# Weight casts moved from VectorE to GpSimd, and weight loads moved within the attention loop

## The diff under test

`load_weight_cols` gets an argument for the engine that casts, and returns the semaphore along with its value. In phase 2, and for the first two slices of the output projection, the cast is issued on GpSimd; the loads of phase 1 and of phase 3 stay on VectorE. In the attention loop the load of the next slice is emitted at step 6 instead of step 2, and that of the next value slice, once for each key/value head, at step 12 instead of 5.

```diff
-def load_weight_cols(p, ns, dram_slice, wbuf, n_rows, wb_free, alt=False):
+def load_weight_cols(p, ns, dram_slice, wbuf, n_rows, wb_free, alt=False,
+                     conv_eng="vector"):
...
-        out = p.op("vector",
+        csem = ns.S_G if conv_eng == "gpsimd" else ns.S_V
+        out = p.op(conv_eng,
                    lambda e, o=wbuf[:, c0 * 128:(c0 + nch) * 128], i=stg[:, 0:rows]:
-                   e.tensor_copy(o, i), waits=w, inc=ns.S_V)
-        setattr(ns, freekey, (ns.S_V, out))
+                   e.tensor_copy(o, i), waits=w, inc=csem)
+        setattr(ns, freekey, (csem, out))
         done += rows
-    return out
+    return (csem, out)
...
         cval = load_weight_cols(p, ns, dram[:, col0:col0 + 128], ns.wb[sel], E,
-                                ns.wb_free[sel])
+                                ns.wb_free[sel], conv_eng="gpsimd")
...
-                if n == min(2, len(allg) - 1):
+                if n == min(6, len(allg) - 1):
                     if g + 1 < GQ:
...
-                if n == min(5, len(allg)) and g == GQ - 1 and h + 1 < HKV:
+                if n == min(12, len(allg)) and g == GQ - 1 and h + 1 < HKV:
...
         cval = load_weight_cols(p, ns, ns.woT[:, eb * 128:(eb + 1) * 128],
-                                ns.wb[sel], E, ns.wb_free[sel])
+                                ns.wb[sel], E, ns.wb_free[sel],
+                                conv_eng="gpsimd")
```

More of the change, by code:

```diff
@@ L402, in emit_phase1 @@
         for tc in range(TCH):
-            w = [(S_V, acat_c), (S_V, v_scE)] if (c == 0 and tc == 0) else ()
+            w = [acat_c, (S_V, v_scE)] if (c == 0 and tc == 0) else ()
             t_low = p.op("tensor", lambda e, c=c, tc=tc, st=(c == 0), sp=(c == NEC - 1):
@@ L444, in proj @@
                 if c == 0 and tc == tcs[0]:
-                    w = [(S_V, conv_val), ns.psm_free] + list(extra)
+                    w = [conv_val, ns.psm_free] + list(extra)
                 lastv = p.op("tensor", lambda e, c=c, tc=tc, wb=wb_,
@@ L820, in emit_phase3 @@
                 if c == 0 and tc == 0:
-                    w = [(S_V, wo_c[eb])]
+                    w = [wo_c[eb]]
                     if eb == 0:
```

## The program it belongs to

```python
xn = _layernorm(x)
q = rope((xn @ Wq.T) as 32 heads); k = rope((xn @ Wk.T) as 8 heads)
v = (xn @ Wv.T) as 8 heads
attn = softmax(where(causal, q @ k.T / sqrt(128), min))      # 4 query heads share a k, v
s = (attn @ v) as (T, E) @ Wo.T
scores = 8 * softmax(xn @ Wr.T + br)
low = einsum('bsd,hrd->bshr', xn, A)                         # 8 experts of rank 16
g = silu(2 * einsum('bshr,hor,bsh->bso', low, B, scores))
out = x + s * g
```

## Baseline

| | before |
|---|---|
| median of 3 runs | 4620.26 us (4603.64 to 5093.66) |
| profiled execution, its own time | 4605.52 us |
| its span, slowest core (the cores: 4559.9 to 4603.9) | 4603.9 us |
| PE (TensorE matmul) busy | 3474.5 us, 75% |
| PEld (TensorE weight load) busy | 1694.8 us, 37% |
| DVE (VectorE) busy | 1034.9 us, 22% |
| ACT (ScalarE) busy | 1129.4 us, 25% |
| POOL (GpSimd) busy | 417.7 us, 9% |

### Profiler output for the unedited kernel

One profiled execution on the slowest core, in us unless ns is written; L12 is line 12 of the kernel. 1 busy time (PEld: TensorE's weight loads), 2 busy tenths in 40 slices (PEclk: granted clock), 3 DMA queues, 4 the chain that ended last, 5 costly groups with the idle time before them and its releaser, 6 DMA issues. The chain is left out here.

```text
span 4603.9 us, 50488 instructions; the slowest of 8 cores (4559.9 to 4603.9 us)
## 1 busy us (share of the span) xinstructions
PE 3474.5 (75%) x17444; PEld 1694.8 (37%) x17444; DVE 1034.9 (22%) x2388; ACT 1129.4 (25%) x1843; POOL 417.7 (9%) x645
## 2 busy tenths in 40 slices
PE   2444687787788697787878778778875888888888
PEld 1222243443334343343433434333332333333333
DVE  3442222122222222222222222212211111111111
ACT  2442023322413314323322422332340000000000
POOL 0000001000100101101000100100110111111111
PEclk9999788898898898898898888889887999999999
DMA  3331201111110201111020111111044433433432
GB/s 111 94 99 47 63 25 44 44 39 34 56 37 28 61 22 47 42 42 44 26 60 24 46 54 29 44 44 39 27 159 132 134 123 112 144 110 114 143 110 74
DMA packets 368612, 313.90 MB, mean 68 GB/s; under 512 B 9960, under 2 KB 337904, under 8 KB 359408
## 3 DMA queue, kind: packets, MB, share of 16 engines
q1 hardware_dynamic: 354544, 260.33, 20.0%
q10 hardware_dynamic: 13824, 50.34, 2.7%
HBM read 260.31 MB, written 50.33 MB: 67 GB/s over the span
## 5 line engine op out<-in xcount | busy, mean ns | idle before, releaser
L448 PE MATMUL ps_main<-big,wb 128*128 128x512 bf16 x6144 | 1370.8, 386 | 31.6 <-ACT qk_raw L463 18.7
L828 PE MATMUL ps_W<-big,wb 128*128 128x512 bf16 x4096 | 936.7, 393 | 126.6 <-DVE outb L841 126.6
L448 PEld LDWEIGHTS ps_main<-big,wb 128*128 128x128 bf16 x6144 | 606.6, 99 | 781.3 <-issue 85.6
L660 ACT ACTIVATE pT<-ps_main,sml 128x1024 bf16<-128x1024 f32 (+1 forms) x640 | 671.1, 1075 | 266.8 <-PE ps_main L637 210.5
L828 PEld LDWEIGHTS ps_W<-big,wb 128*128 128x128 bf16 x4096 | 410.1, 101 | 653.4 <-issue 205.8
L671 POOL TENSOR_TENSOR pT<-pT,cm_b 128x128 bf16<-128x128 bf16 x512 | 259.8, 531 | 3176.6 <-ACT pT L660 3175.6
L696 PE MATMUL ps_ctx<-vT_b,pT 128*128 128x129 bf16 x4352 | 453.7, 247 | 117.3 <-POOL pT L671 53.6
L204 DVE CAST wb<-stB 128x2048 bf16<-128x2048 f32 x132 | 162.6, 1231 | 1503.0 <-PE ps_W L828 889.4
L637 PE MATMUL ps_main<-q_b,k_b 128*128 128x512 bf16 x1280 | 451.2, 439 | 60.7 <-ACT qk_raw L463 30.5
L696 PEld LDWEIGHTS ps_ctx<-vT_b,pT 128*128 128x128 bf16 x4352 | 350.8, 112 | 355.4 <-issue 291.4
L493 PE MATMUL ps_ctx<-id_f,ctok 128*128 128x128 f32 x512 | 144.4, 344 | 393.1 <-ACT ctok L719 389.1
(11 more groups left out here) (66 smaller groups left out, 1116.7 us busy)
## 6 DMA issues: line engine op xcount, KB each, us to landing
stB<-wqT SPq DMA_DIRECT2D x64, 1024.0 KB, 6.2
stB<-woT SPq DMA_DIRECT2D x34, 1024.0 KB, 6.2
xTb<-xT SPq DMA_DIRECT2D x32, 1024.0 KB, 7.7
outT<-outb ACTq DMA_DIRECT2D x32, 1024.0 KB, 7.8
stA<-woT SPq DMA_DIRECT2D x30, 1024.0 KB, 8.6
stA<-x_tok SPq DMA_DIRECT2D x32, 512.0 KB, 3.7
stB<-x_tok SPq DMA_DIRECT2D x32, 512.0 KB, 3.7
stB<-wkT SPq DMA_DIRECT2D x16, 1024.0 KB, 5.6
```

Of the source, the lines that this page charges most:

```text
L448: e.matmul(psm[:, tc * 512:(tc + 1) * 512], wb[:, c * 128:(c + 1) * 128], big[:, c * T + tc * 512:c * T + tc * 512 + 512], start=st, stop=sp),
L660: e.activation(pT[:, sc * 1024 + t0:sc * 1024 + nn * 512], psm[:, hf * 1024 + t0:hf * 1024 + nn * 512], AF.Exp, bias=ns.sml[:, 54:55], sca ...
L828: e.matmul(psW[:, tc * 512:(tc + 1) * 512], wb[:, c * 128:(c + 1) * 128], big[:, c * T + tc * 512:c * T + tc * 512 + 512], start=st, stop=sp),
```

## On the chip

Change in run time: -5.0%.

The changed kernel took 4371.88 us (median of 8 runs), beside 4602.03 us for the kernel before (10 runs): ratio 0.9495, 95% interval 0.9473 to 0.9518. It is 230 us faster; 156 us were forecast. In some executions the cores of one die ran at a lower clock, whatever the kernel; ratios, and the times given for experiments, leave those out, and one experiment (the engine alone) is read on a core of the other die.

What follows compares the result with a forecast made beforehand. Every engine works on short items in the attention loop, so what holds up TensorE's in-order transposes sets the time. 299 us saved less 143 us of new stall gives 156 us, from 4620 to about 4465 us, range 4350 to 4590.

Steps and rivals of the forecast that it cites:

- 31 waits of 9.65 us before the transposes, 299 us, go: Attention loop: casts and landing wait leave VectorE's queue ahead of the reciprocals in 31 heads; nearly all 299 us goes.
- A one-input cast on GpSimd costs about 2.5 us: Weight-slice cast on GpSimd: estimated at about half the two-input add's 5.0 us for 2048 columns, so 2.5 us.
- Landing wait and two casts, less the 7.11 us between two masks: GpSimd's queue between masks: 6.74 + 5.0 - 7.11 = 4.6 us of new stall a head, 143 us in all.
- The value slices are even: Seven value slices, moved to the twelfth step, meet the last masks the same way; taken as no net change.
- The way to the other side: GpSimd casts priced like the add, held up by VectorE to 6 us: stall 361 us against 299, kernel near 4680 us.
- the first term: Idle time before the context transposes: 31 x 9.65 = 299 us, nearly all expected to go.

Runs made afterwards that it cites:

- the engine alone: Changed kernel (phase 2 casts on GpSimd) with the loads back at their old steps 2 and 5: 4526.03 and 4536.87 us, ratio to before 0.9806.

## Afterwards

### Why the prediction was right, and where its sizes were off

**Main cause.** The change gains because the casts of the next weight slice, and above all the wait of the second for its transfer, no longer stand in VectorE's queue right ahead of the reciprocals that finish a block of context. They cost TensorE 9.65 us a time; its idle time before the transposes fell from 393.1 to 68.5 us. The gain is not larger because the same wait, now 7.22 us, stands in GpSimd's queue ahead of causal masks: the idle time before the value matmuls rose from 117.3 to 252.4 us. That it is the wait, and neither the engine nor the casts' work, is shown by leaving all casts on VectorE, with the first half of a load at step 5 and the second at step 9: 4254 to 4261 us, faster than the change. With both halves together at step 6, casts on VectorE, the kernel took 4428 to 4433 us. Halves six steps apart with the casts on GpSimd gave 4231 to 4244 us.

The Trainium skill bears on this: its page "TensorE: Matmul & The Clock Gate", section "Architectural detail: the array is 16× 32×32, not 1× 128×128", says that ScalarE and VectorE take their queues in strict order, and each of GpSimd's cores its own. The trace agrees: in one query head of the kernel before, VectorE was done with the first cast at 1511.21 and began nothing until 1517.95, though the value matmuls that the reciprocals behind it wait for had ended by 1509.8.

Point by point:

- *31 waits of 9.65 us before the transposes, 299 us, go.* Right in mechanism; 324.6 us went. The trace of before has 31 such waits of 8.25 to 10.67 us, 290 us together, and seven more behind the value slices, 6.4 to 8.2 us, 49 us together, which the sum left out; after the change none over 1.5 us is left. Not all of a 9.65 us stall can go: the same wait was 0.55 us after the change.
- *A one-input cast on GpSimd costs about 2.5 us,* half of the two-input add's price. Too high: 1905 ns on average, 1.55 times VectorE's 1227. The page "GPSIMD Engine Reference" of the Trainium skill, section "Engine selection", has one-input work on GpSimd at roughly line rate and two-input work about twice as slow as on VectorE; the trace agrees roughly on the second, 1262 ns for GpSimd's 128x512 add against 680 ns for VectorE's 128x512 multiplication (one of its inputs in PSUM), and has the one-input cast at 1.55 times.
- *Landing wait and two casts, less the 7.11 us between two masks: 4.6 us of new stall a head, 143 us in all.* The form of the sum was right: with the measured terms it is 7.22 + 2 x 1.89 - 7.11 = 3.89 us, the very wait for the masks in one head after the change. The total was near, 135.1 us, partly by luck: two errors offset. The trace after has 30 waits for masks of 2.1 to 5.6 us behind query and key slices, 102 us together where 143 were forecast, and seven of 4.8 to 6.8 us behind value slices, 39 us, where nothing was.
- *The value slices are even.* About right, 49 us before the transposes before and 39 us at the masks after, but the sum counted them on neither side.
- *Left out: TensorE's clock.* PE busy time fell by 38.3 us for the same matmuls, and the granted clock in the attention phase rose from 0.88 to 0.93. In the windows of one head (us, busy time of PE, PEld, DVE, ACT, POOL, then the granted clock, DMA share, GB/s) the kernel before goes from full clock to about half after the 9.65 us of idling:

```profile
1505.00:1510.00 5.00, 3.06 (x18) 1.15 (x18) 4.58 (x7) 4.20 (x5) 3.12 (x4) 1.00 0.00 0
1510.50:1519.80 9.30, 0.00 (x0) 0.00 (x0) 2.21 (x6) 0.40 (x2) 0.00 (x0) 0.69 0.41 113
1521.20:1524.60 3.40, 2.92 (x20) 2.25 (x21) 0.33 (x2) 1.18 (x2) 0.81 (x2) 0.54 0.97 267
```

  After the change the same stretch stays at full clock, and the dip follows the smaller stall at the masks instead:

```profile
1427.00:1430.50 3.50, 3.27 (x32) 2.08 (x33) 0.50 (x3) 2.26 (x4) 1.89 (x5) 1.00 0.00 0
1437.90:1441.60 3.70, 0.00 (x0) 0.00 (x0) 0.00 (x0) 1.13 (x2) 2.32 (x3) 1.00 0.16 59
1441.70:1444.60 2.90, 2.90 (x14) 1.47 (x14) 0.67 (x4) 0.92 (x1) 1.01 (x3) 0.50 0.70 209
```

  0.54 and 0.50 are near the lower of the two levels, 1.2 GHz. Here the slow matmuls come behind the stall. But they come without one too. With all casts on VectorE and the halves of a load split, the clock fell to 0.50 in a head in which TensorE had waited at most 0.93 us at a time since the projection and was busy for 1.57 of the 2.60 us ahead of the fall:

```profile
1383.40:1386.00 2.60, 1.57 (x8) 0.49 (x8) 2.51 (x4) 2.49 (x3) 1.50 (x3) 0.97 0.00 0
1386.37:1389.10 2.73, 2.42 (x9) 0.64 (x7) 2.05 (x7) 1.51 (x4) 1.25 (x2) 0.50 0.00 0
1390.90:1396.00 5.10, 5.07 (x30) 3.43 (x31) 1.47 (x3) 2.02 (x2) 2.57 (x4) 0.50 0.45 123
```

  The stalls are gone in that kernel and in the split on GpSimd, and yet PE busy time is 3450.0 and 3437.1 us, no lower than the 3436.2 of the change. How much of the 38.3 us is owed to the stalls themselves is therefore not shown.
- *Left out: the first key projection* no longer waits for a cast queued behind VectorE's work of the phase before: idle time before the projections fell from 31.6 to 21.4 us.
- *The way to the other side* (a GpSimd cast at the price of the two-input add, held up by VectorE to 6 us) did not come about: no cast took over 2.35 us.

The forecast of 4465 us was 93 us above the 4371.88 measured, which lies 22 us inside the fast end of the range of 4350 to 4590 us. Of the 93 us, 18 are the starting point, 4620.26 us from three runs where ten gave 4602.03. Of the 230 us gained the forecast had 156; at the level of the spans the missing terms are the value slices' share of the first term less what that term had too much (25.6), the shorter PE busy time (38.3), the first projection (10.2) and the masks (7.9). All four went the same way.

Moving the loads within the loop was more than an accompaniment: with the engine changed and the old steps kept the kernel took 4526 to 4537 us, some 70 us less than before; with the new steps and all casts on VectorE 4428 to 4433, some 170 us less. In both a block of cast, landing wait and cast meets the next item of its queue, and only the lead it is given differs.

Not settled: what lowers the clock in heads without a long stall, and why PE busy time is 62 us longer with the engine alone (3498.2 us) than with both parts.

### What to carry to other kernels

Look in the timeline for an instruction that waits for a transfer and ask what stands behind it in its queue: the price is the wait less the lead, and another engine only changes whose work is held up. Where one staging buffer serves two transfers, emit the second cast so much later that its data have landed, between items that are due; here that gave more than the change of engine, with no new buffer. When a stall goes, read the granted clock as well as the idle time, but do not count on it: here the change took 38.3 us off PE busy time, and the splits that removed the remaining stalls took off nothing more.

### What the runs showed of the hardware that was not expected

GpSimd's work took longer while VectorE was in the rotary embedding, two-input work on SBUF. In the changed kernel four masks took 3.12 us there and 1.65 us later in the same loop:

```profile
1420.96 3.12 POOL L673 TENSOR_TENSOR pT<-pT,cm_b 128x128 bf16<-128x128 bf16 x4 [31.70 <-ACT pT L662]
...
1421.31 0.82 DVE L476 TENSOR_TENSOR q_b<-qk_raw,cos_b 64x1024 bf16<-64x1024 bf16 x1
...
1452.40 1.65 POOL L673 TENSOR_TENSOR pT<-pT,cm_b 128x128 bf16<-128x128 bf16 x4 [9.69 <-ACT pT L662]
```

With GpSimd's casts left at the old steps the first of a pair began under the same work and took longer than the second:

```profile
1465.38 2.35 POOL L206 CAST wb<-stB 128x2048 bf16<-128x2048 f32 x1
1473.69 1.89 POOL L206 CAST wb<-stB 128x2048 bf16<-128x2048 f32 x1 [5.97 <-DMA stB<-wqT]
```

VectorE's own multiplications took 0.82 us beside them, against 0.68 in the first half, where GpSimd was idle. The Trainium skill's page "SBUF — State Buffer", section "Who interferes with whom", says that a VectorE instruction with two SBUF inputs contends with a GpSimd instruction that reads SBUF; these rows agree, and no run isolated it.
